# The attention stage as a written-out pipeline over eight sequences, with one step list per engine, three rotating PSUM pairs and the norms on ScalarE

## The diff under test

The loop over pairs becomes straight-line code over all eight sequences. Each engine has a list of steps, each with a lag; in turn t the step `x.lag` is done for sequence t - lag. On TensorE the lists put steps of three or four different sequences between two steps of the same one. The PSUM halves that a sequence owned become three areas of 1024 columns, handed out in TensorE's order to whatever step comes next, each freed by the engine that empties it; the KV sums and denominators get small areas of their own, two each. x has three load buffers instead of two. The eight subtract-and-multiply instructions of each norm go from VectorE (`tensor_scalar`) to ScalarE (`activation` with scale and bias), for which GpSimd also computes -mean/deviation. GpSimd adds the output bias to x as soon as x has landed. The arithmetic is otherwise the same, as are the later stages.

```diff
-            A = [PS[u][:, 0:GN] for u in range(2)]
-            B = [PS[u][:, GN:2 * GN] for u in range(2)]
+            TENSOR_A = ("PQ.3 KV.3 PO.5 TX.2 TA.4 PK.2 PV.2 NM.3").split()
+            SCALAR_A = ("TE.10 QF.8 NO.11 XT.7").split()
+            VECTOR_A = ("Y.6 KF.3 VV.3 AT.4 KM.3").split()
+            GPSIMD_A = ("RT.3 XB.0").split()
+            def turns(names):
+                lags = [int(x.split(".")[1]) for x in names]
+                for t in range(SEQ + max(lags)):
+                    for x, lag in zip(names, lags):
+                        if 0 <= t - lag < SEQ:
+                            yield x.split(".")[0], t - lag
+            PAIR_OF = {(x, g): n % 3 for n, (x, g) in enumerate((x, g) for x, g in turns(TENSOR_A) if x != "KV")}
+            pair = [PS[c // 2][:, (c % 2) * GN:(c % 2 + 1) * GN] for c in range(3)]
+            kv_sum = [PS[1][:, 2 * BANK + u * (BANK // 2):][:, 0:D + 1] for u in range(2)]
+            den_sum = [PS[1][:, 3 * BANK + u * (BANK // 2):][:, 0:GT * HEADS] for u in range(2)]
 # SyncE
-                    with sp.Fori(0, SEQ // 2) as pair:
+                    for g in range(SEQ):
+                        if g >= 3:
+                            sp.wait_ge(a_xfree, 1).then_inc(a_xfree, -1)
+                            sp.wait_ge(a_xturned, 1).then_inc(a_xturned, -1)
+                        sp.dma_start(x_ld[g % 3][:], x_tiles[:, g * GT:(g + 1) * GT, :]).then_inc(a_x[g % 3], 16)
 # GpSimd
+                        if what == "XB":
+                            g.wait_ge(a_x[at % 3], 16 * (at // 3 + 1))
+                            if at >= 2:
+                                g.wait_ge(a_xbfree, 1).then_inc(a_xbfree, -1)
+                            own(nc.gpsimd.tensor_tensor(xb[u][:], x_ld[at % 3][:], bc_tiles(w["bo"]), ALU.add))
+                            g.sem_inc(a_xb, 1)
+                            g.sem_inc(a_xfree, 1)
+                        elif what == "RT":
+                            g.wait_ge(a_moments, 1).then_inc(a_moments, -1)
+                            nc.gpsimd.tensor_scalar(nm[u][:], mv[u][:, :, 0], -1.0, None, ALU.mult)
+                            own(nc.gpsimd.tensor_scalar(ve[u][:], mv[u][:, :, 1], LN_EPS, None, ALU.add))
+                            own(nc.gpsimd.tensor_tensor(rs[u][:], ve[u][:], minus_half[:, 0:GT], ALU.pow))
+                            nc.gpsimd.tensor_tensor(nm[u][:], nm[u][:], rs[u][:], ALU.mult).then_inc(a_norm, 1)
 # ScalarE
+                        if what == "XT":
+                            own(nc.scalar.copy(xT[u][:], pair[c]))
+                            s.sem_inc(a_free[c], 1)
+                            s.sem_inc(a_xT, 1)
+                            s.sem_inc(a_xturned, 1)
...
+                        elif what == "NO":
+                            s.wait_ge(a_norm, 1).then_inc(a_norm, -1)
+                            for t in range(GT):
+                                last = nc.scalar.activation(X[:, at * GT + t, :], y[u][:, t, :], ACT.Identity, bias=nm[u][:, t:t + 1],
+                                                            scale=rs[u][:, t:t + 1])
+                            last.then_inc(a_yfree, 1)
 # VectorE (KF, VV, KM and AT compute what they did, on pair[c], kv_sum and den_sum)
+                        elif what == "Y":
+                            v.wait_ge(a_xb, 1).then_inc(a_xb, -1)
+                            if at >= 2:
+                                v.wait_ge(a_yfree, 1).then_inc(a_yfree, -1)
+                            own(nc.vector.tensor_tensor(y[u][:], tiles_of(pair[c]), xb[u][:], ALU.add))
+                            v.sem_inc(a_free[c], 1)
+                            v.sem_inc(a_xbfree, 1)
+                            for t in range(GT):
+                                nc.vector.bn_stats(st[u][:, t, :], y[u][:, t, :]).then_inc(v_own, 1)
+                            v.wait_ge(v_own, GT).then_inc(v_own, -GT)
+                            for t in range(GT):
+                                last = nc.vector.bn_aggr(mv[u][:, t, :], st[u][:, t, :])
+                            last.then_inc(a_moments, 1)
 # TensorE
+                    def take(what, at):
+                        c = PAIR_OF[what, at]
+                        pe.wait_ge(a_free[c], 1).then_inc(a_free[c], -1)
+                        return pair[c]
+                    for what, at in turns(TENSOR_A):
+                        u = at % 2
+                        if what == "TX":
+                            pe.wait_ge(a_x[at % 3], 16 * (at // 3 + 1))
+                            turned(take(what, at), x_ld[at % 3], a_act)
+                        elif what in ("PK", "PV"):
+                            if what == "PK":
+                                pe.wait_ge(a_xT, 1).then_inc(a_xT, -1)
+                            project(take(what, at), xT[u], w[what[1].lower()], a_dve)
+                        elif what == "KV":
+                            pe.wait_ge(a_kf, 1).then_inc(a_kf, -1)
+                            pe.wait_ge(a_vv, 1).then_inc(a_vv, -1)
+                            for t in range(GT):
+                                mm = nc.tensor.matmul(kv_sum[u], kf[u][:, t, :], vv[u][:, t, 0:D + 1], start=t == 0, stop=t == GT - 1)
+                            mm.then_inc(a_dve, 1)
...
```

More of the change, by code:

```diff
@@ L93, in tiles_of @@
             return t.rearrange("p (t d) -> p t d", d=w) if n else t
[L95 to L123, removed]
         wa_stack = ctx.enter_context(ExitStack())
@@ L131, in program, with pb @@
         with ExitStack() as ph:
[L132 to L136, removed]
-            attT, xb, y = pb("attT", [P, GN]), pb("xb", [P, GT, D]), pb("y", [P, GT, D])
[L138 to L141, removed]
+            def pb(name, shape, n=2):
+                tiles = [sb(f"a_{name}{u}", shape, F32, ph) for u in range(n)]
+                return tiles if n > 1 else tiles[0]
+            x_ld, xT, kf, vv = pb("x", [P, GT, D], 3), pb("xT", [P, GN]), pb("kf", [P, GT, D]), pb("vv", [P, GT, D + 2])
+            kv, qf, den, att = pb("kv", [P, D + HEADS]), pb("qf", [P, GN]), pb("den", [P, GT, HEADS], 1), pb("att", [P, GT, D])
+            attT, xb, y = pb("attT", [P, GN]), pb("xb", [P, GT, D]), pb("y", [P, GT, D])
+            st, mv = pb("st", [P, GT, 6]), pb("mv", [P, GT, 2])
+            ve, rs, nm = pb("ve", [P, GT]), pb("rs", [P, GT]), pb("nm", [P, GT])
+            (a_const, a_wa, a_zero, a_zeroed, a_x0, a_x1, a_x2, a_xfree, a_xturned, a_act, a_dve, a_xT, a_qf, a_kf, a_vv, a_kv, a_att, a_attT,
+             a_xb, a_xbfree, a_moments, a_norm, a_yfree) = [
+                sem("a_" + n) for n in ("const wa zero zeroed x0 x1 x2 xfree xturned act dve xT qf kf vv kv att attT xb xbfree "
+                                        "moments norm yfree").split()]
+            a_x = (a_x0, a_x1, a_x2)
+            a_free = [sem(f"a_free{c}") for c in range(3)]
             decay = const[:, CONST["decay"]]
@@ L152, in _ @@
                 def _(sp):
-                    sp.dma_start(const[:], const_in).then_inc(s_const, 16)
-                    sp.dma_start(wa[:], wa_in).then_inc(s_wa, 16)
-                    with sp.Fori(0, SEQ // 2) as pair:
-                        for u in range(2):
-                            sp.wait_ge(s_xfree, 1).then_inc(s_xfree, -1)
-                            sp.dma_start(x_ld[u][:], x_tiles[:, bass.ds(pair * (2 * GT) + u * GT, GT), :]).then_inc((s_x, s_x1)[u], 16)
+                    sp.dma_start(const[:], const_in).then_inc(a_const, 16)
@@ L171, in _, with own @@
[L171 to L183, removed]
+                    def own(ins):
+                        ins.then_inc(g_own, 1)
+                        g.wait_ge(g_own, 1).then_inc(g_own, -1)
@@ new lines, in _ @@
+                    own(nc.gpsimd.memset(minus_half[:], -0.5))
+                    nc.gpsimd.memset(zeros[:], 0.0).then_inc(a_zero, 1)
+                    g.wait_ge(a_wa, 16)
+                    for what, at in turns(GPSIMD_A):
+                        u = at % 2
[12 more added lines that the diff above has]
+                            nc.gpsimd.tensor_tensor(nm[u][:], nm[u][:], rs[u][:], ALU.mult).then_inc(a_norm, 1)
@@ L185, in _, with own @@
                 @block.scalar
                 def _(s):
[L187 to L198, removed]
+                    def own(ins):
+                        ins.then_inc(a_own, 1)
+                        s.wait_ge(a_own, 1).then_inc(a_own, -1)
@@ new lines, in _ @@
+                    s.wait_ge(a_wa, 16)
+                    for what, at in turns(SCALAR_A):
+                        u = at % 2
+                        c = PAIR_OF.get(({"XT": "TX", "QF": "PQ", "TE": "TA"}.get(what), at))
+                        if c is not None:
+                            s.wait_ge(a_act, 1).then_inc(a_act, -1)
+                        if what == "XT":
[3 more added lines that the diff above has]
+                            s.sem_inc(a_xturned, 1)
+                        elif what == "QF":
```

(158 more changed lines are left out.)

8 lines of the change are left out of this document (4 added, 4 removed).

## The program it belongs to

```python
q, k, v = heads(x @ W_q.T + b_q), heads(x @ W_k.T + b_k), heads(x @ W_v.T + b_v)
dec = exp(-arange(N) / N)
qf, kf = relu(q) * dec, relu(k) * dec
KV = einsum('bhnd,bhne->bhde', kf, v)
Ksum = kf.sum(axis=2)
denom = einsum('bhnd,bhd->bhn', qf, Ksum) + EPS
out = einsum('bhnd,bhde->bhne', qf, KV) / denom[..., None]
x = layernorm(x + (out @ W_o.T + b_o))
# then, unchanged: an attention and mixture-of-experts layer, a selective scan, a ternary MLP
```

## Where the time went without the edit

| | before |
|---|---|
| time, median of 3 runs | 2558.87 us (2556.88 to 2560.79) |
| the profiled execution: time, span | 2553.99 us, 2552.2 us |
| busy over the span: PE, DVE, ACT, POOL | 1758.9, 1466.9, 1258.1, 1594.4 us |
| first stage: last instruction ends | 210.5 us |
| next stage: first instruction starts | 211.3 us |
| mean granted TensorE clock over the span | 0.852 |

### Its profile

How to read it: one execution, slowest core, us unless ns; L and a number is a source line. 1 busy time by engine, 2 the same in 40 slices (tenths; PEclk the granted TensorE clock), 3 DMA queues, 4 the chain that set the end, 5 groups by cost and what they waited for, 6 DMA issues and landing times. The chain is left out here.

```text
span 2552.2 us, 26661 instructions
## 1 busy us (share of the span) xinstructions
PE 1758.9 (69%) x6288; PEld 977.1 (38%) x6288; DVE 1466.9 (57%) x1915; ACT 1258.1 (49%) x1492; POOL 1594.4 (62%) x1046
## 2 busy tenths in 40 slices
PE   6773777400079833637888888878878888867977
PEld 6663565300068611213333334334333333333433
DVE  4554666430011114778788687687787787787711
ACT  1112443200034315625867867867767868755522
POOL 1113998337700055888878878878978976886700
PEclk8886788655589966867999899999999999988989
DMA  1240000021144214556656556656656655566500
GB/s 48 103 164 1 1 1 1 0 93 51 39 139 155 105 50 133 197 194 217 197 182 227 197 181 224 204 172 225 214 185 208 215 197 191 185 229 212 180 13 9
DMA packets 119081, 353.32 MB, mean 138 GB/s; under 512 B 17057, under 2 KB 33881, under 8 KB 118688
## 3 DMA queue, kind: packets, MB, share of 16 engines
q1 hardware_dynamic: 110752, 336.02, 38.9%
q0 software_dynamic: 8192, 15.89, 1.8%
HBM read 309.63 MB, written 43.12 MB: 138 GB/s over the span
## 5 line engine op out<-in xcount | busy, mean ns | idle before, releaser
L1408 POOL TENSOR_TENSOR m_h<-m_h,m_Cs 128x1024 f32<-128x1024 f32 x256 | 607.1, 2378 | 190.5 <-POOLq L1407 131.8
L1215 DVE TENSOR_TENSOR_SCAN m_h<-m_dA,ps 128x1024 f32<-128x1024 f32 x256 | 585.3, 2286 | 121.2 <-DVEq L1212 93.3
L1457 PE MATMUL ps<-m_h,const 128*128 128x512 f32 x512 | 279.3, 673 | 135.8 <-PEq L1455 135.8
L1203 DVE TENSOR_TENSOR ps<-m_Bs,ps 128x1024 f32<-128x1024 f32 x256 | 313.5, 1225 | 37.4 <-DVEq L1199 29.8
L1081 ACT ACTIVATE m_dA<-m_delta,m_rate 128x1024 f32<-128x1024 f32 x256 | 286.8, 1144 | 47.6 <-ACTq L1078 41.0
L1414 POOL TENSOR_TENSOR m_h<-m_h 128x1024 f32<-128x1024 f32 x128 | 301.9, 2359 | 10.0
L1364 POOL DMA_INDIRECT m_got<-slot_outs,m_slots x128 | 129.4, 1011 | 225.9 <-POOLq L1362 189.6
L1537 PE MATMUL ps<-m_hb,wf 128*128 128x512 f32 x512 | 243.7, 632 | 35.8 <-PEq L1437 26.4
L1086 ACT ACT_TABLE_LOAD x143 | 183.5, 1283 | 165.0 <-ACTq L1085 163.5
L1537 PE MATMUL ps<-m_ha,wf 128*128 128x512 f32 x512 | 230.8, 601 | 13.9 <-PEq L1444 9.8
L1457 PEld LDWEIGHTS ps<-m_h,const 128*128 128x128 f32 x512 | 103.4, 211 | 280.5 <-issue 280.5
(11 more groups left out here) (204 smaller groups left out, 2947.0 us busy)
## 6 DMA issues: line engine op xcount, KB each, us to landing
m_Bs<-bc_rows SPq DMA_DIRECT2D x256, 512.0 KB, 4.8
m_Cs<-bc_rows SPq DMA_DIRECT2D x256, 512.0 KB, 4.0
slot_rows<-zeros SPq DMA_DIRECT2D x20, 512.0 KB, 15.7
e_xe<-slot_rows SPq DMA_DIRECT2D x16, 640.0 KB, 3.8
slot_outs<-e_ye SPq DMA_DIRECT2D x32, 320.0 KB, 2.1
a_x<-x_dram SPq DMA_DIRECT2D x8, 512.0 KB, 3.8
x_res<-X SPq DMA_DIRECT2D x8, 512.0 KB, 5.6
e_we<-moe_dram SPq DMA_DIRECT2D x16, 256.0 KB, 2.6
```

The costliest lines, as they stand in the source:

```text
L1203: product = nc.vector.tensor_tensor(dBx, Bs[u % RB][:], dxp, ALU.mult)
L1215: nc.vector.tensor_tensor_scan(h[u % 4][:], dA[u % RA][:], dBx, 0.0, ALU.mult, ALU.add)._wait_ge(v_product, 1).then_inc(v_scan, 1)
L1408: product = nc.gpsimd.tensor_tensor(h[u % 4][:], h[u % 4][:], Cs[u % RB][:], ALU.mult)
L1457: mm = nc.tensor.matmul(acc[:, col[c]], ident, h[u % 4][:, col[c]], start=False, stop=n == NS - 1)
```

## Forecast, written ahead of the run

One pair's chain bound the first stage, then TensorE would: 8.2 us start, 130 TensorE, about 6 filling, a few in turns, about 15 drain, ending near 162 instead of 210.5; 2558.9 - 48 = 2511 us, range 2500 to 2528.

## On the chip

The kernel now needs 2.3% less time.

| | before | after |
|---|---|---|
| time, median | 2557.88 us (4 runs, 2554.37 to 2560.79) | 2497.75 us (4 runs, 2494.83 to 2500.28) |
| ratio to before | | 0.9765, 95% interval 0.9747 to 0.9783 |
| the profiled execution: time, span | 2553.99, 2552.2 us | 2496.13, 2494.2 us |
| first stage: last instruction ends | 210.5 us | 154.0 us |
| TensorE in the first stage: busy, matmul records | 136.3 us, 928 | 120.7 us, 928 |

The change saved 60.1 us at the median.

A forecast was written before the change was run, and what follows sets the result against it.

The forecast's parts named there:

- What bounded the stage before: First stage: bound by the chain of one pair of sequences, no engine; VectorE idles 20.3 us before its norms.
- That TensorE becomes the limit: First stage, new order: TensorE at 17.0 us per sequence becomes the limit, VectorE needing some 13 with its waits.
- The size of TensorE's work: First stage: the granted clock rises from 0.87 to about 0.91, making TensorE's 136.3 us into 130 us.
- The other terms: First stage besides TensorE's work: x at 8.2 us, about 6 us filling, a few us in turns, about 15 us at the end.
- 6 us of bubbles in the filling: Start of the first stage: about 6 us of bubbles while the pipeline fills.
- about 3 in the turns: Turns of the first stage: a few us for imperfect fit.
- 15 for the drain: After TensorE's last full turn: about 15 us for division, transpose back, projection, residual, moments, root and norms.
- The zero writes: First stage: they end near 135 us and don't bind.
- Sum and range: First stage ends near 162 us instead of 210.5, gain 48 us; whole kernel 2511 us, range 2500 to 2528.
- The way to the other side: First stage: TensorE waits for areas, turns cost 25.5 us instead of 17, stage 235 us, time 2583 us; slower 0.03.

## Looking back

### Why the prediction was right in its direction and too small

**The main cause of the measured outcome.** The first stage was a chain of handoffs in which TensorE stood still for 49.8 us between its first matmul at 8.2 us and its last one's end at 194.3 us, and ran at a mean granted clock of 0.87 in between (by the column, which leaves out the slow start). Of the 49.8 us, 37.7 were two waits at each of the three turns from pair to pair, for a VectorE that was held up by the norms and their roots; with the norms on ScalarE and nothing else but the loop written out, they shrank to 9.0 us. After the change TensorE stands still for 15.4 us in 136.1 and runs at full clock from about 16 to 136 us, so the stage ends at 154.0 us instead of 210.5. These 56.5 us are what the change saved, within the interval of the whole kernel's gain (60.1 us by a ratio of 0.9765, whose interval means 55 to 65 us). They add up on TensorE:

| | before | after | saved |
|---|---|---|---|
| first matmul starts | 8.2 | 7.3 | 0.9 |
| busy, the same 928 records | 136.3 | 120.7 | 15.6 |
| idle until the last matmul ends | 49.8 | 15.4 | 34.4 |
| from there to the stage's end | 16.2 | 10.6 | 5.6 |
| sum | 210.5 | 154.0 | 56.5 |

**What bounded the stage before: right.** The prediction said that the chain of one pair bound it and no engine, above all the turn from pair to pair, where the norms stood on VectorE. Taking the norms off VectorE alone, with the loop written out and the pairs kept, brought the stage's end from 210.5 to 172.8 us; writing the loop out alone brought it to 207.2. One reading in it was wrong: it said that no transpose of the next pair may start while VectorE waits for the roots. Those of the next pair's first sequence did start, at 46.4 us in the first turn, before the roots were there; those of the second waited 8.0 us, and 4.0 to 5.4 us more were lost before the Q projection.

**That TensorE becomes the limit: right for the full turns, and tested.** A full turn takes 15.27 us. With 1.4 us more of VectorE's work in each it still takes 15.27; with the Q projection done twice it takes 16.99.

**The size of TensorE's work: wrong, and this is the step that failed.** The prediction took 130 us for it, at a clock risen from 0.87 to 0.91. It took 120.7 us, as TensorE ran at full clock over all of the pipeline but its first 9 us and its end. That term alone is 9.3 us too large. The prediction had read the clock as a mean that shifts a little with load. The rows show two levels and what came before each. Full clock held through every turn with waits of 0.75 to 0.88 us; the drain's last 16 matmuls, after waits of 2.40 and 2.32 us close together, ran at 0.50 and took 3.75 us instead of 1.95. With that 1.8 us and the 2.8 us that the slow start cost (1.94 instead of 1.04 and 5.67 instead of 3.81 us) taken off, the work would be 116 us at full clock throughout, an estimate. The price was then measured by itself: in the pair order with the norms on ScalarE, dummy transposes put into the wait of 2.5 us in each pair and into the wait of 2.8 to 3.2 us at each turn of pairs raised the clock to 1.00 in the stretch looked at, and the stage, counted from its first matmul, took 152.3 us instead of 164.2, though TensorE did 118 transposes more. The Trainium skill, "TensorE: Matmul & The Clock Gate", section "Loop structure matters more than you think", says that the loop nest decides whether matmuls stay at the high clock, and that those of the next iteration should follow immediately. The trace agrees in the turns, with a granted clock of 1.00 up to 136 us.

**The other terms: right within about 2 us each.** The rest of the sum was a start at 8.2 us, 6 us of bubbles in the filling, about 3 in the turns, and 15 for the drain. Measured: start at 7.3 us; 2.9 + 1.2 + 1.6 = 5.8 us in the filling; 4.7 us of waits in the drain and 10.6 us behind the last matmul, 15.3 together; the remaining 15.4 - 5.8 - 4.7 = 4.9 us in the turns. So 162 us were forecast and 154.0 measured: TensorE's work came out 9.3 us below its term, the start 0.9 below, and the other terms together 2 above. The zero writes ended before the stage did, as forecast, and didn't bind: the DMA engines moved nothing from 130 us on.

**Sum and range.** A gain of 48 us was forecast for the stage, 56.5 measured there and 60.1 for the whole. The time of 2497.75 us lies 2.3 us below the lower bound of 2500. The clock made the forecast of the stage too high by 9.3 us; that the time fell just outside the range also took the 3.6 us of the gain at the median that don't come from the stage, and they may be chance. With the stage's 56.5 us alone the time would have been 2501.4 us.

**The way to the other side didn't happen.** It was that three areas handed out in a fixed order make TensorE wait each turn until a turn costs 25.5 us. The one wait per turn is 0.85 us. It ends at 99.68 us in the turn shown, behind ScalarE's copy of transposed x (done at 99.19 us); VectorE had read the area that comes next by 98.69 us. So it was for transposed x, not for an area, though by only 0.5 us. Whether two areas would do wasn't tried.

**What each part was worth.** In steps, from the first matmul on: writing the loop out 2.3 us; norms to ScalarE, still in pairs, 35.8 us; then full clock 11.9 us (by the dummy work, net of what that takes); the interleaving as it is, over the pair order at full clock, 5.6 us. But the order of the steps decides their price. In the pipeline the norms on VectorE cost only 8.1 us (stage end 162.5 instead of 154.0 us, time 2506.62 us), as work of other sequences covers them. Pipeline and moved norms mostly remove the same waiting: each alone brings about 38 to 48 of the 56.5 us.

**What stays open.** The rest of the kernel is the same code and took 1.5 us less in the profiled executions; the median gained 3.6 us more than the stage. The second stage alone took 331.5 to 339.8 us in the traces of these kernels, so no part of those 3.6 us can be given a cause. Why it differs is open too, beyond what the windows in the last section show.

### What to carry to other kernels

Where one engine is to become the limit, price its work at the clock that it gets when it doesn't wait, not at the mean clock of a trace in which it waits: here the same matmuls took 120.7 instead of 136.3 us. Two cures for one wait don't add up; moved norms were worth 35.8 us in the old order and 8.1 us in the pipeline, so test each with the other in place. A wait of TensorE that can't be removed may be worth filling, where the trace shows half clock behind it: 16 or 18 throwaway transposes per wait shortened a stage of 164 us by 12.

### What the runs showed of the hardware that wasn't expected

Waits of 2.5 us of TensorE, with work between them, can be followed by half clock, and the matmuls behind them pay for it: in the pair order with the norms on ScalarE the two output projections of one pair took 5.74 us against 3.74 with dummy work in the wait. But they need not be. The kernel before has the same wait in every pair, and behind it these projections took 5.28, 3.74, 5.36 and 3.74 us. The last of the four:

```profile
189.69 1.06 PE L292 MATMUL ps<-const,a_att 128*128 128x128 f32 x8 [2.51 <-PEq L290]
190.59 3.74 PE L297 MATMUL ps<-wa,a_attT 128*128 128x128 f32 x32
```

What decides between the two wasn't tested.

The granted clock column can't be trusted at the start of a kernel: it shows 1.00 there in every trace, while in the kernel after the first 8 transposes took 1.94 us instead of 1.04. The durations of equal instructions show the clock.

The unchanged second stage ran at a different mean clock in different executions, and its time follows. Windows from the first stage's end to the first scatter; the kernel with the Q projection done twice, the kernel before, the change, written out, and pair order with norms on ScalarE:

```profile
166.80:498.30 331.50, 202.79 (x1032) 158.82 (x1032) 189.54 (x442) 113.21 (x193) 222.07 (x201) 0.76 0.00 1
```

```profile
210.50:542.50 332.00, 204.18 (x1032) 159.85 (x1032) 189.53 (x442) 113.16 (x192) 222.01 (x200) 0.76 0.00 1
```

```profile
154.03:487.20 333.17, 206.25 (x1032) 163.80 (x1032) 190.29 (x442) 113.15 (x193) 220.06 (x200) 0.75 0.00 1
```

```profile
207.17:544.10 336.93, 210.94 (x1032) 167.69 (x1032) 190.31 (x442) 113.36 (x192) 220.18 (x200) 0.74 0.00 1
```

```profile
172.80:512.60 339.80, 216.46 (x1032) 172.39 (x1032) 190.63 (x442) 113.19 (x193) 220.02 (x201) 0.72 0.00 1
```

The same 1032 matmul records take 203 to 216 us, and the stage is up to 8.3 us longer where they take longest; the other engines' busy times hardly move. So a stage's own end in the trace says more here than the total of a single run.

VectorE's norms slowed down beside GpSimd. Before the change, eight of them took

```profile
60.27 1.99 POOL L178 TENSOR_TENSOR a_xb<-a_x,wa 128x1024 f32<-128x1024 f32 x1
...
60.44 5.45 DVE L110 TENSOR_SCALAR X<-a_y,a_mv,a_rs 128x128 f32 x8 [2.54 <-DVEq L108]
...
62.78 2.00 POOL L178 TENSOR_TENSOR a_xb<-a_x,wa 128x1024 f32<-128x1024 f32 x1 [0.53 <-POOLq L177]
```

5.45 us while GpSimd added the bias to x (the longest of the eight took 2.08 us, the median 0.34), and at the end of the stage, with GpSimd idle,

```profile
208.35 2.14 DVE L110 TENSOR_SCALAR X<-a_y,a_mv,a_rs 128x128 f32 x8 [2.53 <-DVEq L108]
```

2.14 us. In the pipeline with the norms on VectorE the two didn't meet, and all 64 took 17.1 us instead of 27.0. The Trainium skill, "GPSIMD Engine Reference", section "1. Specifications", says that GpSimd and VectorE share their SBUF interfaces, with contention where VectorE's instruction has two SBUF inputs or is in a mode that uses two ports. The trace agrees with the sharing, with 5.45 against 2.14 us; in which mode these instructions ran it doesn't show.
